# The low-rank up-projection matmul issued as two 256-column halves

**Profile.** One profiled execution on the slowest core, in us unless ns is written; L12 is line 12 of the kernel. 1 busy time (PEld: TensorE's weight loads), 2 busy tenths in 40 slices (PEclk: granted clock), 3 DMA queues, 4 the chain that ended last, 5 costly groups with the idle time before them and its releaser, 6 DMA issues.

```text
span 2888.0 us, 32659 instructions
## 1 busy us (share of the span) xinstructions
PE 2875.0 (100%) x12672; PEld 2379.8 (82%) x12672; DVE 888.0 (31%) x615; ACT 663.8 (23%) x480; POOL 334.8 (12%) x265
## 2 busy tenths in 40 slices
PE   8999999999999999999999999999999999999999
PEld 7888888888888888888888888888888888888887
DVE  4233332333223332233322333223322233223222
ACT  3222222222222222222222221222212222122211
POOL 1111101111111111111111111111111111111110
PEclk9999999999999999999999999999999999999999
DMA  5234332343322433224332243223442234322232
GB/s 181 98 118 146 134 108 93 117 145 134 109 99 110 147 133 109 105 103 157 125 107 105 104 159 132 104 97 113 150 141 103 91 124 139 142 102 91 102 124 79
DMA packets 67875, 345.29 MB, mean 120 GB/s; under 512 B 7444, under 2 KB 8596, under 8 KB 31636
## 3 DMA queue, kind: packets, MB, share of 16 engines
q1 hardware_dynamic: 49136, 311.45, 30.9%
q10 hardware_dynamic: 18724, 33.64, 3.2%
HBM read 311.50 MB, written 33.55 MB: 119 GB/s over the span
## 4 chain that ended last, share of the span: by engine, by line
PE 99%; DMA 0%; DVE 0%; ACT 0%; SPq 0%; POOL 0%; issue 0%
PE o_ps L571 16%; PE o_ps L570 16%; PE o_ps L569 16%; PE y_ps L543 16%; PE y_ps L545 16%; PE y_ps L544 16%; PE y_ps L552 1%; PE o_ps L497 1%; PE o_ps L498 1%; DMA w_in<-in_base_units 0%; DMA x_in<-in_x_units 0%; DVE w_lo L378 0%; ACT w_hi L262 0%; SPq L131 0%; SPq L135 0%; DVE o_st L444 0%
## 5 line engine op out<-in xcount | busy, mean ns | idle before, releaser
L378 DVE TENSOR_TENSOR w_lo<-w_in,w_hi 128x2048 fp32r<-128x2048 f32 x255 | 590.1, 2314 | 1540.3 <-ACT w_hi L262 1540.3
L262 ACT CAST w_hi<-w_in 128x2048 fp32r<-128x2048 f32 x255 | 486.9, 1910 | 1807.6 <-PE y_ps L545 772.9
L569 PE MATMUL o_ps<-w_hi,y_hi 128*128 128x512 f32 x2048 | 796.7, 389 | 0.0
L570 PE MATMUL o_ps<-w_lo,y_hi 128*128 128x512 f32 x2048 | 796.7, 389 | 0.0
L571 PE MATMUL o_ps<-w_hi,y_lo 128*128 128x512 f32 x2048 | 796.7, 389 | 0.0
L543 PE MATMUL y_ps<-x_hi,w_hi 128*128 128x512 f32 x2032 | 790.5, 389 | 1.0 <-DVE w_lo L378 1.0
L545 PE MATMUL y_ps<-x_hi,w_lo 128*128 128x512 f32 x2032 | 790.5, 389 | 0.0
L544 PE MATMUL y_ps<-x_lo,w_hi 128*128 128x512 f32 x2032 | 790.5, 389 | 0.0
L225 POOL TENSOR_TENSOR w_in<-w_in,strip 128x512 f32<-128x512 f32 x255 | 331.6, 1300 | 2509.0 <-DMA w_in<-in_base_units 1259.6
L570 PEld LDWEIGHTS o_ps<-w_lo,y_hi 128*128 128x128 f32 x2048 | 384.4, 188 | 79.9
L569 PEld LDWEIGHTS o_ps<-w_hi,y_hi 128*128 128x128 f32 x2048 | 384.4, 188 | 79.8
(11 more groups left out here) (28 smaller groups left out, 261.4 us busy)
## 6 DMA issues: line engine op xcount, KB each, us to landing
w_in<-in_weight_units SPq DMA_DIRECT2D x128, 1024.0 KB, 4.8
w_in<-in_base_units SPq DMA_DIRECT2D x127, 1024.0 KB, 4.8
out_y<-o_st ACTq DMA_DIRECT2D x128, 256.0 KB, 2.7
x_in<-in_x_units SPq DMA_DIRECT2D x28, 1024.0 KB, 6.5
b_in<-in_lora_b_rows SPq DMA_DIRECT2D x32, 256.0 KB
x_in<-in_x_units SPq DMA_DIRECT2D x16, 256.0 KB, 4.7
w_in<-in_base_units SPq DMA_DIRECT2D x4, 256.0 KB, 5.9
a_in<-in_lora_a_cols SPq DMA_DIRECT2D x8, 128.0 KB, 2.6
```

Source lines behind the costliest of these rows:

```text
L262: nc.scalar.copy(w_hi[g % 2][:, :, :].rearrange("p k o -> p (k o)"), w_in[g % 2][:, :]).then_inc(w_hi_done, 1)
L378: nc.vector.tensor_tensor(w_lo[g % 2][:, :, :].rearrange(flat), w_in[g % 2][:, :], w_hi[g % 2][:, :, :].rearrange(flat).bitcast(F32), ALU. ...
L569: nc.tensor.matmul(o_ps[m][:, :], y_hi[:, k, s], wh[:, r, :], start=(k == 0), stop=False)
L570: nc.tensor.matmul(o_ps[m][:, :], y_hi[:, k, s], wl[:, r, :], start=False, stop=False)
```

**Timings so far.**

- time, median of 3 runs: 2890.27 us (2890.26 to 2890.55)
- profiled execution: span 2888.0 us; beside it 2890.27 us, the median time, since its own is not listed
- PE (matmul): 2875.0 us busy, 100%, 12672 matmuls
- PEld (weight load): 2379.8 us, 82%, 12672 loads
- DVE, ACT, POOL: 31%, 23%, 12%
- chain that ended last: PE 99%; L552 alone 1%
- idle of TensorE's matmuls: 8.3 us before the first, 1.0 us once at L543
- granted TensorE clock, mean: 1.000

**Reference program.**

```python
def layer0(x, ids):                      # rank 16, 32 adapters
    y = einsum('bsd,od->bso', x, base_weight) + base_bias
    h = einsum('bsd,brd->bsr', x, lora_A_w[ids])
    return y + einsum('bsr,bor->bso', h, lora_B_w[ids])
x = x + layer0(x, itok_B_6_15)
x = x + einsum('bsi,boi->bso', x, weight[itok_B_3_7])
```

**Patch.** Each up-projection matmul over 512 token columns is issued as two matmuls over 256 columns each, with the same stationary operand `b_rows[:, o]`, into the two halves of the same bank. The semaphore is raised by the second.

```diff
-                            nc.tensor.matmul(y_ps[m][:, :], b_rows[:, o], h_rows[:, :], start=False, stop=True
-                                             ).then_inc(y_summed, 1)
+                            for half in range(2):
+                                cols = slice(half * (S // 2), (half + 1) * (S // 2))
+                                mm_up = nc.tensor.matmul(y_ps[m][:, cols], b_rows[:, o], h_rows[:, cols],
+                                                         start=False, stop=(half == 1))
+                            mm_up.then_inc(y_summed, 1)
```

**Outcome.** Run time stayed within half a per cent, up by 0.15%.

| | before | after |
|---|---|---|
| time, median (lowest to highest) | 2890.15 us (2889.68 to 2891.03) | 2894.57 us (2894.13 to 2895.72) |
| ratio | | 1.0015, 95% interval 1.0008 to 1.0022 |
| span of the profiled execution | 2888.0 us | 2892.8 us |

The kernel became 4.42 us slower, 34.5 ns for each of the 128 pairs. These are the groups of matmuls (line, engine, operation, tiles, count, then busy us, mean ns, idle us before), first before the change, then after it; the three product lines have kept their numbers L543 to L545, the pair is L554.

The account below looks back on a forecast made before the run. TensorE was taken to bound the kernel. A fixed 14 ns for each of 128 extra matmuls gave 1.8 us and a likeliest 2892.0 us, or nothing added if those 14 ns grow with the columns; range 2890 to 2912 us.

Parts of the forecast that it names:

- TensorE sets the end and everything added lies on its path: Whole kernel: TensorE waits for no engine at the up-projection; 128 added matmuls and 128 weight loads all count on it.
- The later release of the sum: Up-projection's bank: the result is released slightly later, but its next user is a chunk away; no time was added for it.
- the extra loads are not merged: Up-projection pairs: 128 weight loads are added, since L543 and L544 share a stationary operand yet each has 2,032 loads.
- 14 ns of each 227 ns spacing are paid once per matmul: Each up-projection pair: 512 columns take 213 ns, the remaining 14 ns recur with the extra matmul, 128 x 14 ns = 1.8 us.
- the 241 of the sum: Each up-projection pair: predicted time 2 x (107 + 14) = 241 ns instead of 227, other matmuls' spacing unchanged.
- The way to be slower: Up-projection pairs: loads can't hide behind 256 columns, 376 ns per pair, 19 us more, 2909 us; chance of slower 0.32.

**Why the prediction held, and which of its terms did not.**

The change put two matmuls of 256 columns in the place of each of 128 matmuls in a stream of 512-column ones, and the kernel went from 2890.15 to 2894.57 us, ratio 1.0015 (1.0008 to 1.0022). The forecast was no change that matters, 2892.0 us with a range of 2890 to 2912, and the time lies in it.

**Main cause.** A weight load of 128 columns that runs behind a matmul of 256 columns, that is, beside it and for the next one, makes the matmuls that follow late. Each pair adds 33.3 ns, of which 27.5 ns lie on the five matmuls behind it; 128 pairs make 4.27 us of the measured 4.42. With one of the halves left out, so that no matmul and no load was added, the five matmuls behind the other half were still 26.7 ns late in sum, and the kernel saved 10.7 us where 113 ns of columns per bank would have been 14.5. Length and load have to meet: with the 512-column matmul issued twice no matmul was late (29.3 us more, 29.0 of them its spacing), and with a 256-column matmul followed by one whose load has 32 columns, all that followed kept their 226.7 ns.

**That TensorE sets the end and everything added lies on its path** held: behind its start TensorE idles 0.2 us in all after the change (1.0 before), and the chain of work that ended last is still 99% TensorE. The later release of the sum cost nothing: no matmul waits for it.

**That the extra loads are not merged** held: the pair has 256 loads for 256 matmuls.

**That 14 ns of each 227 ns spacing are paid once per matmul**, which made the forecast's 1.8 us, failed. The first half starts the second 113.3 ns later, half of 226.7, not 107 + 14 = 121 ns. In this trace the 14 ns grow with the columns. The pair takes 232.4 ns, not the 241 of the sum, and even its 5.8 ns are as much as the first matmul behind a lone half is late (232.5 against 226.7), so they may be the first step of the same delay. The term is worth 128 x 5.8 ns, 0.7 us, at most.

**What the sum lacked** is the effect on the matmuls behind the pair. It priced the changed instructions and took the spacing of the others for fixed. The forecast's 1.8 us and the measured 4.4 us have the same sign by different mechanisms: the term that was counted is smaller than thought, and one that was not counted is the larger. That the sum came so near is luck.

**The way to be slower**, a load of 188 ns that must end before its own matmul starts, at 19 us, did not come: behind the two short matmuls the loads' rows end 78 and 72 ns after their matmuls have started, and the distances are 113 and 119 ns, not 188. That a load behind 256 columns is what goes wrong was nearer to the cause than the sum was; its price was more than four times too high. The Trainium skill, page "TensorE: Matmul & The Clock Gate", section "LDWEIGHTS (loading the stationary operand)", gives a load columns / 1.2 ns, which makes an estimate of 107 ns for 128 columns and 27 ns for 32. The trace agrees with the difference, 188 - 108 = 80 ns, but its rows are some 81 ns longer; by the estimate of 107 ns a load would fit behind 113 ns, and the runs show a delay all the same.

**What stays open** is why five matmuls are late. Within the runs the rule is: a load whose row is 5 to 39 ns shorter than the distance it runs behind (188 behind 227, 108 behind 113) leaves the stream even; one that is 75 ns longer (188 behind 113) or 119 ns shorter (108 behind 227) sets off a tail of 20 to 27 ns. That is a description of the two load widths and two lengths that ran, not a mechanism. Too little room and too much also end alike: the last four late distances are 235.8, 228.4, 232.5 and 230.9 ns behind a lone 256-column matmul, and 235.9, 228.3, 232.5 and 230.8 ns where a 32-column load ran behind 512 columns. So the tail may be how the stream settles after being put out of step; no run tests that.

**What to carry to other kernels.**

Price a change of matmul length by the starts of the matmuls behind it too, not by the changed instructions alone: in an even stream of loads and matmuls, one odd pair of lengths cost more behind itself (27.5 ns) than on itself (5.8 ns). If short matmuls are needed, put them next to each other: two neighbours cost 33 ns here, the same two apart 53 ns. When groups that a change didn't touch grow by a little, look at their place behind the changed ones in the timeline.

**What the runs showed of the hardware that was not expected.**

- The spacing of float32r matmuls goes with the columns: 226.7 ns for 512, 113.3 ns for 256, with no fixed part that shows. The Trainium skill, page "TensorE: Matmul & The Clock Gate", section "Back-to-back issue gap", gives columns / 2.4 + 2.5 ns for an isolated matmul at the full clock (granted here: 1.000), an estimate of 216 and 109 ns. For a stream of loads and 512-column matmuls the same section gives about 131 ns. The measurement is 11 and 4 ns above the first and 96 ns above the second, and it decides here.
- Late matmuls were there before the change as well, after a pause of TensorE. In the kernel before, after a wait near 21 us, the distances are 306, 235, 233, 236, 224, 231, 236, 228, 233 and 230 ns before they settle at 227; the last four are, to a nanosecond, those of the tails above:

```profile
21.18 0.39 PE L523 MATMUL y_ps<-x_hi,w_lo 128*128 128x512 f32 x1
22.58 0.47 PE L543 MATMUL y_ps<-x_hi,w_hi 128*128 128x512 f32 x1 [1.02 <-DVE w_lo L378]
22.89 0.40 PE L544 MATMUL y_ps<-x_lo,w_hi 128*128 128x512 f32 x1
23.12 0.40 PE L545 MATMUL y_ps<-x_hi,w_lo 128*128 128x512 f32 x1
23.36 0.40 PE L543 MATMUL y_ps<-x_hi,w_hi 128*128 128x512 f32 x1
```

- A smaller load can cost more: with a 32-column load on the first half alone, a pair cost 40 ns instead of 33.
